# Haar product from sums and differences of the weights' halves, and first loads on two queues

### Which function is being tuned?

```python
loc = conv(x, pl_w, pl_b, stride=16)
loc = dwconv(gelu(loc), pl_dw, pl_pw, pl_pwb)
g = wavelet_packet(x)                 # 4 levels, 3 -> 768 channels, 6x6 pixels
g = gelu(conv(g, pg_w1, pg_b1))       # 768 -> 192 channels
g = gelu(dwconv(g, pg_dw, pg_pw, pg_pwb))
glob = conv(g, pg_w2, pg_b2)
h = (1.0 - gate) * loc + gate * glob
...                                   # three depthwise stages, layer norms, projection
...                                   # 8 experts (192 -> 768 -> 192), two for each token
```

### What does the change do?

The rows of the Haar matrix come in pairs: rows 2i and 2i+1 are equal in the first 128 columns and opposite in the last 128. The weights are now laid out so that rows 2i and 2i+1 lie on the same partition, in `w1t_s[:, 0]` and `w1t_s[:, 1]`. VectorE writes their sum and difference into a new tile `pairs`, in four pieces, and TensorE multiplies each piece once by a 128x128 matrix `had_s` (every second row, first 128 columns): four matmuls in place of eight. The twelve small filler matmuls ahead of the product are gone. The two halves of the weights are loaded by SyncE and by ScalarE, and of the four quarters of x the two with kh = 1 are now issued by ScalarE.

```diff
--- before.py
+++ after.py
@@ -80,8 +80,9 @@
 
         vecs = sb("vecs", [P, NVEC])
         rowb = sb("rowb", [P, 2 * D + E])
-        had_s = sb("had_s", [P, 2, 256])
+        had_s = sb("had_s", [P, P])
         w1t_s = sb("w1t_s", [P, 2, CIN * D])
+        pairs = sb("pairs", [P, 2, CIN * D])
         arena = sb("arena", [P, KT * (NPX + 2 * D)])
         x_s = arena[:, 0:KT * NPX].rearrange("p (k c) -> p k c", k=KT)
         embed = arena[:, KT * NPX:].rearrange("p (k c) -> p k c", k=KT)
@@ -193,6 +194,7 @@
         diag_rdy = sem("diag_rdy")
         mid_tap = sem("mid_tap")
         tap_mm = sem("tap_mm")
+        paired = sem("paired")
         had_mm = sem("had_mm")
         had_cp = sem("had_cp")
         emb_mm = sem("emb_mm")
@@ -296,17 +298,20 @@
             queue.dma_start(yg[0:w, t, :, :],
                             yd[row:row + 2 * w, :].rearrange("(p c) d -> p c d", c=2)).then_inc(d_yg[t], 16)
 
+        def load_x(queue, g, kh):
+            ks = slice(kh * KT // 2, (kh + 1) * KT // 2)
+            queue.dma_start(x_s[:, ks, g * HPX:(g + 1) * HPX], x[g, :, ks, :]).then_inc(d_x[2 * g + kh], 16)
+
         block = ctx.enter_context(nc.Block())
 
 
         @block.sync
         def _(sp):
             sp.dma_start(had_s[:], had).then_inc(d_had, 16)
+            sp.dma_start(w1t_s[:, 0, :], w1t[:, 0, :]).then_inc(d_had, 16)
             sp.dma_start(embed[:, :, 0:D], plw).then_inc(d_plw, 16)
             for g in range(2):
-                for kh in range(2):
-                    ks = slice(kh * KT // 2, (kh + 1) * KT // 2)
-                    sp.dma_start(x_s[:, ks, g * HPX:(g + 1) * HPX], x[g, :, ks, :]).then_inc(d_x[2 * g + kh], 16)
+                load_x(nc.sync, g, 0)
             sp.dma_start(pw_s[:], pw).then_inc(d_pw, 16)
             sp.dma_start(layout_s[:], layout).then_inc(d_misc, 16)
             sp.dma_start(route_s[:], route).then_inc(d_route, 16)
@@ -500,9 +505,11 @@
 
         @block.scalar
         def _(act):
-            act.dma_start(w1t_s[:], w1t).then_inc(d_had, 16)
+            act.dma_start(w1t_s[:, 1, :], w1t[:, 1, :]).then_inc(d_had, 16)
             act.dma_start(vecs[:], vec).then_inc(d_vec, 16)
             act.dma_start(id_s[:], ident).then_inc(d_id, 16)
+            for g in range(2):
+                load_x(nc.scalar, g, 1)
             act.dma_start(proj_s[:], projw[:, 0:2 * D].rearrange("p (t d) -> p t d", t=2)).then_inc(d_proj, 16)
             act.dma_start(projb_s[:], projw[0:1, 2 * D:3 * D]).then_inc(d_proj, 16)
             act.dma_start(cls_s[LAST:LAST + B, :], cls.to_broadcast([B, D])).then_inc(d_cls, 16)
@@ -708,6 +715,10 @@
             dve.wait_ge(unit_rdy, 1)
             nc.vector.memset(unit[DB:DB + 1, :], 1.0).then_inc(unit_rdy, 1)
             link(nc.vector.memset(mv[:], 0.0))
+            dve.wait_ge(d_had, 48)
+            for pt, op in enumerate((ALU.add, ALU.subtract)):
+                for cs in (slice(0, 2 * D), slice(2 * D, 3 * D)):
+                    nc.vector.tensor_tensor(pairs[:, pt, cs], w1t_s[:, 0, cs], w1t_s[:, 1, cs], op).then_inc(paired, 1)
             dve.wait_ge(d_vec, 16)
 
             dve.wait_ge(a_done, 1)
@@ -963,16 +974,11 @@
             pe.wait_ge(zeroed, 1)
             for k in range(4):
                 mm(ps[:, 0, 0:XW], zero[:, 0:P], zero[:], start=True, stop=True)
-            for k in range(6):
-                for b, r in enumerate((LO, HI)):
-                    mm(ps[:, b, 0:P], zero[r, 0:P], zero[r, 0:P], start=True, stop=True)
-            pe.wait_ge(d_had, 32)
             for pt in range(2):
                 b = 4 + 2 * pt
                 for bank, cs in ((b, slice(0, 2 * D)), (b + 1, slice(2 * D, 3 * D))):
-                    for k in range(2):
-                        last = mm(ps[:, bank, 0:cs.stop - cs.start], had_s[:, k, pt * P:(pt + 1) * P],
-                                  w1t_s[:, k, cs], start=(k == 0), stop=(k == 1))
+                    pe.wait_ge(paired, 2 * pt + bank - b + 1)
+                    last = mm(ps[:, bank, 0:cs.stop - cs.start], had_s[:], pairs[:, pt, cs], start=True, stop=True)
                 last.then_inc(had_mm, 1)
 
             def embed_half(g):
@@ -1285,8 +1291,8 @@
     plw = t["pl_w"].reshape(D, KP).T.reshape(KT, P, D).transpose(1, 0, 2)
 
     w1t = t["pg_w1"].reshape(D, 256, CIN)
-    w1t = np.concatenate([w1t[P:], w1t[:P]]).transpose(1, 2, 0).reshape(2, P, CIN * D).transpose(1, 0, 2)
-    had = haar_matrix().reshape(2, P, 256).transpose(1, 0, 2)
+    w1t = np.concatenate([w1t[P:], w1t[:P]]).transpose(1, 2, 0).reshape(P, 2, CIN * D)
+    had = haar_matrix()[::2, :P]
     pw = np.zeros((P, 6, 2, D), f32)
     for i, (name, rows) in enumerate([("pl_pw", 0), ("pg_pw", DB), ("pg_w2", DB), ("f1_pw", 0), ("f2_pw", 0),
                                       ("f3_pw", 0)]):
```

### What does the profiler show before the change?

The page is one execution under the profiler, slowest core; times in us unless marked ns, Lnnn a source line. Parts: engine busy times, 40 slices in busy tenths (PEclk is TensorE's granted clock), DMA queues, the critical chain, the costliest instruction groups (busy, mean ns, idle before and its releaser), DMA issues.

```text
span 190.5 us, 3187 instructions
## 1 busy us (share of the span) xinstructions
PE 168.6 (88%) x1072; PEld 145.7 (76%) x1072; DVE 94.8 (50%) x277; ACT 61.8 (32%) x147; POOL 102.2 (54%) x219
## 2 busy tenths in 40 slices
PE   7999998899996799129979899999999988999980
PEld 5777774468664586129978799999999977999960
DVE  1017899899878783685933032442222205200045
ACT  0353728675344455830021222222222022221000
POOL 1299986760004313118774788888898775222212
PEclk9999999999999999955999999999999999999999
DMA  5997038999999920002213900000001211000243
GB/s 187 314 388 302 0 120 266 254 256 249 263 275 282 374 95 5 0 2 83 83 73 88 325 0 3 0 2 3 0 0 45 78 68 44 21 22 24 73 160 96
DMA packets 13635, 23.44 MB, mean 123 GB/s; under 512 B 1788, under 2 KB 10001, under 8 KB 13491
## 3 DMA queue, kind: packets, MB, share of 16 engines
q1 hardware_dynamic: 10862, 18.68, 32.9%
q0 software_dynamic: 1248, 2.76, 4.0%
q10 hardware_dynamic: 1508, 1.80, 3.0%
HBM read 17.92 MB, written 5.31 MB: 122 GB/s over the span
## 4 chain that ended last, share of the span: by engine, by line
PE 77%; DVE 12%; ACT 3%; DMA 3%; issue 2%; POOL 2%; DVEq 0%; POOLq 0%
PE ps L1177 23%; PE ps L1190 17%; PE ps L1051 7%; DVE conv L746 6%; PE ps L986 6%; PE ps L1146 4%; PE ps L1112 2%; PE ps L974 2%; PE ps L965 2%; PE ps L994 2%; PE ps L1113 2%; DMA diag_s<-slot_results 1%; PE ps L995 1%; DMA slot_results<-arena,home 1%; POOL glob L467 1%
## 5 line engine op out<-in xcount | busy, mean ns | idle before, releaser
L1177 PE MATMUL ps<-conv 128*128 128x128 f32 x384 | 45.9, 276 | 2.6 <-ACT conv L663 2.1
L1177 PEld LDWEIGHTS ps<-conv 128*128 128x128 f32 x384 | 44.7, 192 | 3.8 <-ACT conv L663 2.8
L746 DVE SCALAR_TENSOR_TENSOR conv<-conv,vecs 128x240 f32<-128x240 f32 (+1 forms) x94 | 36.9, 453 | 7.1 <-ACT conv L553 6.6
L1190 PE MATMUL ps<-w_s,conv 128*128 x192 | 34.2, 327 | 0.9 <-issue 0.8
L932 DVE COPY arena<-ps 128x192 f32<-128x192 f32 x16 | 5.7, 358 | 54.2 <-PE ps L1190 41.2
L1190 PEld LDWEIGHTS ps<-w_s,conv 128*128 128x128 f32 x192 | 30.8, 190 | 1.6 <-issue 1.6
L663 ACT COPY conv<-ps 128x256 f32<-128x256 f32 x16 | 6.0, 372 | 67.1 <-PE ps L1168 42.4
L491 POOL DMA_INDIRECT slot_results<-arena,home x16 | 17.6, 1099 | 17.0 <-DVE arena L932 13.8
L986 PE MATMUL ps<-arena 128*128 128x288 f32 x72 | 17.7, 407 | 0.0
L483 POOL DMA_INDIRECT slot_rows<-sent,slots x10 | 11.9, 1185 | 10.2 <-DVE slots L856 7.5
L881 DVE COPY conv<-w_s 128x1536 f32 x16 | 15.7, 981 | 1.9 <-issue 1.9
(11 more groups left out here) (230 smaller groups left out, 251.5 us busy)
## 6 DMA issues: line engine op xcount, KB each, us to landing
w_s<-in_w SPq DMA_DIRECT2D x8, 576.0 KB, 16.8
w_s<-in_w SPq DMA_DIRECT2D x8, 384.0 KB
slot_rows<-zero SPq DMA_DIRECT2D x1, 2048.0 KB, 23.7
arena<-in_x SPq DMA_DIRECT2D x4, 432.0 KB, 9.7
w_s<-in_w SPq DMA_DIRECT2D x8, 192.0 KB
pw_s<-in_pw SPq DMA_DIRECT2D x1, 1152.0 KB, 11.4
arena<-slot_rows SPq DMA_DIRECT2D x1, 1024.0 KB, 6.4
route_s<-in_route SPq DMA_DIRECT2D x1, 579.5 KB, 10.6
```

The source lines that it names most:

```text
L746: ins = nc.vector.scalar_tensor_tensor(out=o, in0=a, scalar=w, in1=o, op0=ALU.mult, op1=ALU.add)
L1177: last = mm(p1_ps[i % 2][:, c * P:(c + 1) * P], w1_cur[:, i % 2, k * F + c * P:k * F + (c + 1) * P], xs[:, i % 2, k * P:(k + 1) * P], star ...
L1190: last = mm(y_ps[i % 2], hT[:, i % 2, k * P:(k + 1) * P], w2_flat[:, bass.ds(expert * (FK * D) + k * D, D)], start=(k == 0), stop=(k == FK ...
```

### What were the times without the change?

| | |
|---|---|
| time before, median of 3 runs | 195.55 us (193.27 to 197.08) |
| the profiled execution | 192.31 us, span 190.5 us |
| TensorE busy | 168.6 us (88%) |
| VectorE busy | 94.8 us (50%) |
| ScalarE busy | 61.8 us (32%) |
| GpSimd busy | 102.2 us (54%) |

### What was predicted before the run?

Bound twice near 11 us: TensorE's Haar product ends at 11.02 us, the first quarter of x lands at 10.79. About 0 gain there and 0 to 1 us ScalarE loss summed to -0.4 to +1, likeliest +0.1: 195.6 us, between 193.0 and 198.2.

### Did it help?

Change in run time: +1.8%.

The changed kernel took 196.25 us (median, 195.59 to 198.04), the one before 193.29 us (192.07 to 197.08) beside it. The ratio is 1.0182, with a 95% interval from 1.0138 to 1.0226: the change makes the kernel 1.4 to 2.3% slower, about 3.5 us, and whether that is over 2% stays open. The profiled execution took 197.03 us, with a span of 195.2 us against 190.5.

A forecast was written before the change was run, and what follows sets the result against it.

The forecast's parts named there:

- The product gets shorter, but TensorE is early and x is not.: Haar product before the embedding: about 2.1 of its 4.15 us removed, TensorE some 3.5 us early, x not.
- The first quarter of x lands at 10.5 to 11.3 us, so about no change in front of the embedding.: Load before the embedding: 1,360 KB at about the old queue rate, landing at 10.5 to 11.3 us, gain about 0.
- An idle TensorE may start the embedding at half rate: Embedding start, TensorE idle from 7.5 us: half rate, with ScalarE late, adds 4 us, to 199.6; slower by over 2% 0.09.
- ScalarE, with two more loads to issue, uses up its slack and loses 0 to 1 us.: ScalarE before the first Gelu: two x issues of 0.6 to 1.7 us each use up slack, losing 0 to 1 us.
- A later embedding reaches the end almost whole.: Chain from embedding into VectorE's depthwise taps, which had waited only 0.37 us: a later or earlier embedding reaches the end almost whole.
- The sum: Whole kernel: -0.4 to +1 us, most likely +0.1, giving 195.6 us.

### Why was the prediction right about the range and wrong about two of its terms?

The main cause of the slowdown of 1.8% (3.5 us; 1.5% by the medians of all runs): the shorter product ends in a wait, since the embedding needs x. That x comes 1.8 us later than before, for the most part because half of it now shares the DMA engines from a second queue, and TensorE, idle for 4.9 us, falls to 1.2 GHz and runs the first tile of the embedding in 6.0 us in place of 3.2. In the profiled pair the two parts are 1.84 and 2.85 us, together the 4.7 us by which the spans differ. With seven products of zeros in the gap, which kept the clock at 1.00, the ratio was 1.0113 in place of 1.0182, with intervals that still overlap; with all of x back on SyncE's queue and three products of zeros it was 1.0006 (0.9962 to 1.0051; 0.7% by the medians of all runs). That both together make the loss is shown by the last; how much each makes is not.

- **The product gets shorter, but TensorE is early and x is not.** Right. It ended at 7.83 us (I had said 7.5) and then waited for x. Nothing of the 3.2 us saved there could be kept.
- **The first quarter of x lands at 10.5 to 11.3 us, so about no change in front of the embedding.** This term was mis-sized: it landed at 12.61 us. I had counted the bytes up to and with it on its own queue (1,360 KB against 1,264) at about that queue's old rate, and put the sharing with the other queue at nothing. Even so the count was low: 1,264 KB by 10.79 us makes 11.6 us for 1,360 KB, outside my range. The quarter was also issued at 2.34 us in place of 1.89, behind one more load. And the old rate had been helped by ScalarE's queue, which before carried its 576 KB of weights and then small loads. With x on both, SyncE's queue brought 1.40 MB in the first 10.8 us in place of 1.61, at an unchanged total of 258 GB/s. When the quarter landed, ScalarE's queue had moved 1.65 to 1.74 MB in the four profiled runs with x on both queues, and 0.88 to 0.89 MB in the three of the new product with x on one. With all of x back on SyncE's queue the quarter landed at 11.15, 11.5 and 12.19 us in three profiled runs, with x on both at 12.2, 12.61, 12.76 and 13.98 us in four. The old product with the new loads, where the clock did not fall in the first tile, was 0.6% slower, so this part costs time by itself.
- **An idle TensorE may start the embedding at half rate: named as the strongest way to the other side, with a chance of 0.09 for slower by over 2%.** The mechanism happened, and not as the rare case: the clock fell in both profiled runs of the new product with no products of zeros behind it. It was priced at 4 us, with ScalarE late as well; the first tile took 2.85 us longer in the profiled pair. The step that failed was to sum the likeliest case without it. The profile before already had the hint: after 75.8 us TensorE was mostly idle and its granted clock was 0.50 from 81 us. The Trainium skill states in "TensorE: Matmul & The Clock Gate", Part 1, that an idle TensorE runs at 1.2 GHz and a busy one at 2.4. By that rule the gap costs clock, and the trace agrees: idle from 7.83 us, the clock fell in the 12th microsecond (0.85, then 0.50), and the embedding began at 0.50 after 4.9 us without a matmul.
- **ScalarE, with two more loads to issue, uses up its slack and loses 0 to 1 us.** This didn't matter. The two issues took 0.99 us together, and its Gelu table was loaded at 12.83 us, earlier than before (13.06), as both pieces of the product were ready when it came to copy them; it then waited 5.96 us for the first tile.
- **A later embedding reaches the end almost whole.** Right in the profiled pair as a whole: 4.69 us at the first Gelu, 4.69 at VectorE's second stretch, 4.7 at the end. In between it grew to 6.67 us at 111 us, after a second dip of the clock to 0.50 (104 to 107 us) that the kernel before doesn't have, and shrank again.
- **The sum** was -0.4 to +1 us with +0.1 likeliest; it came to about +3.5 us. The time of 196.25 us is inside the 193.0 to 198.2 given and 0.65 above the 195.6. But the median before, 195.55 us of three runs, became 193.29 us of ten. A starting point 2.3 us too high and a loss put some 3 us too low nearly cancelled, so that the number is this near is luck.

What stays open: how the 3.5 us divide. Holding the clock gave back 1.3 us by the ratios, at the edge of what they can tell, while the fallen clock cost the first tile 2.85 us in the profiled pair. The changed kernel's runs differ in their time at half clock (13.6 to 23.0 us, my estimate from span and mean granted clock), that of the kernel before reaches up to 16.4 us, and the landing of x moves by more than 1 us between runs of equal loads. The twelve small products of zeros that the change also took out were not put back alone, so their part in TensorE's early idling isn't known.

### What carries over to other kernels?

Work taken away from an engine ahead of a wait for data is worth nothing until the data comes earlier (here 3.2 us of it gave nothing), and on TensorE it can cost more than it saves, when the new gap lets the clock fall just before the longest run of matmuls. Before moving a load to another queue, ask which transfer is needed first and what will now share the DMA engines with it: here the total stayed at 258 GB/s, and loads that weren't needed yet took their share from the one that was. A filler to hold the clock must be short enough to end before the data is there, also when the engine runs it or the work ahead of it at half rate.

### What did the runs show that I had not expected?

- The same eight passes of the new product (four fp32 matmuls, two passes each) took 2.21 us in the profiled runs of the changed kernel and of the one with seven fillers (2.26 with x on SyncE's queue and no filler), and 4.21 us in three others (eleven, six and three fillers), though TensorE's instructions up to there were the same and the granted clock read 1.00 each time. TensorE's rate at the start isn't shown by the granted clock here: in the profiled run of the kernel before, the first 8 filler passes of 256 columns took 3.78 us, and the product's 16 passes, 288 columns on average, 4.15 us. The Trainium skill's "TensorE: Matmul & The Clock Gate", section "What's actually happening", says that the number of slow matmuls at the start varies between runs; the trace agrees, with 2.21 and 4.21 us.
- The length of the gap alone doesn't tell whether the clock falls. After 3.25 us of idling (10.87 to 14.12 us, seven fillers) the next tile ran at 1.00; after 3.47 us (7.81 to 11.28 us, x on SyncE's queue) the clock fell in the 13th microsecond, with TensorE already at work again. The changed kernel, idle from 7.83 us, lost it in the 12th.
- The same loads landed up to 1.8 us apart: the first quarter of x at 12.2 and 13.98 us in two profiled runs whose loads are equal. The three runs of the new product with x on one queue (11.15 to 12.19 us) and the four with x on both (12.2 to 13.98) only just don't overlap.
